# The turning of the gates behind the logits, in the experts stage of a fused metaformer layer

**Profile.** The page is one execution under the profiler, slowest core; times in us unless marked ns, Lnnn a source line. Parts: engine busy times, 40 slices in busy tenths (PEclk is TensorE's granted clock), DMA queues, the critical chain, the costliest instruction groups (busy, mean ns, idle before and its releaser), DMA issues. The chain is left out here.

```text
span 5857.4 us, 112536 instructions
## 1 busy us (share of the span) xinstructions
PE 5433.4 (93%) x31662; PEld 1941.6 (33%) x31662; DVE 4546.2 (78%) x11509; ACT 3744.8 (64%) x8085; POOL 3680.4 (63%) x6550
## 2 busy tenths in 40 slices
PE   5999998978999998969999989879999989789898
PEld 3222222443222223442222224332222234344443
DVE  6999996557999994559999975579999955477776
ACT  5777885336777883357778863267778843355555
POOL 5888884136888882148888851268888831366666
PEclk6999999987999999969999999979999999899889
DMA  3222221122222221122222211222222211111111
GB/s 73 42 42 42 43 42 41 49 60 44 43 42 43 42 43 43 42 67 43 43 43 42 42 42 43 52 56 43 42 42 42 43 41 48 37 47 47 40 39 33
DMA packets 330230, 262.75 MB, mean 45 GB/s; under 512 B 89744, under 2 KB 288208, under 8 KB 329680
## 3 DMA queue, kind: packets, MB, share of 16 engines
q1 hardware_dynamic: 329680, 256.35, 19.1%
HBM read 69.39 MB, written 50.33 MB: 20 GB/s over the span
## 5 line engine op out<-in xcount | busy, mean ns | idle before, releaser
L1105 DVE TENSOR_REDUCE mx<-ps 128x1 f32<-128x512 f32 x4096 | 2601.5, 685 | 256.4 <-PE ps L643 246.3
L910 ACT ACTIVATE work<-ps 128x512 f32<-128x512 f32 x4096 | 2232.6, 601 | 674.1 <-PE ps L635 654.7
L643 PE MATMUL ps<-work 64*128 64x512 f16 x4096 | 1576.9, 389 | 38.0 <-DMA work<-parts 30.6
L629 PE MATMUL ps<-work 64*128 64x512 f16 x4096 | 1234.2, 382 | 5.4 <-issue 4.4
L635 PE MATMUL ps<-work 64*128 64x512 f16 x4096 | 1216.7, 378 | 0.0
L1405 POOL TENSOR_TENSOR cv_acc<-cv_acc,cv_tmp 128x192 f32<-128x192 f32 (+1 forms) x1792 | 1127.8, 629 | 0.0
L1399 POOL TENSOR_SCALAR cv_tmp<-vT,cw 128x192 f32<-128x192 f32 (+1 forms) x2048 | 899.7, 442 | 319.9 <-POOL cv_acc L1405 319.9
L672 PE MATMUL ps<-work,vaug 128*20 128x512 f32 x8192 | 1080.6, 599 | 18.8 <-ACT o_sb L922 10.5
L973 ACT ACTIVATE work<-ps,cols 128x512 f32<-128x512 f32 x512 | 352.5, 688 | 757.9 <-PE ps L762 754.3
L1314 POOL TENSOR_TENSOR lnr<-mv,konst 128x4 f32<-128x4 f32 (+1 forms) x224 | 45.9, 205 | 1049.5 <-DVE mv L1055 1049.5
L629 PEld LDWEIGHTS ps<-work 64*128 64x128 f16 x4096 | 234.4, 94 | 1179.4 <-ACT work L910 867.2
(11 more groups left out here) (131 smaller groups left out, 7123.3 us busy)
## 6 DMA issues: line engine op xcount, KB each, us to landing
work<-parts SPq DMA_DIRECT2D x4096, 32.0 KB, 2.0
work<-in_x SPq DMA_DIRECT2D x128, 128.0 KB, 2.8
xn_scratch<-work SPq DMA_DIRECT2D x128, 128.0 KB, 2.4
imgT<-xn_scratch SPq DMA_DIRECT2D x128, 128.0 KB, 2.8
imgT<-in_x SPq DMA_DIRECT2D x128, 128.0 KB, 2.7
x_scratch<-imgT SPq DMA_DIRECT2D x128, 128.0 KB, 2.3
att<-x_scratch SPq DMA_DIRECT2D x32, 512.0 KB, 4.3
out<-work SPq DMA_DIRECT2D x32, 512.0 KB, 3.4
```

The source lines that it names most:

```text
L629: pe.matmul(a_bank(n), kcat[rows, t.T.q, h, P * i:P * i + P], qcat[rows, t.T.q, h, :], start=True, stop=False, tile_position=(HALF * odd, ...
L643: pe.matmul(v_bank(n), qcat[rows, win.q, mh, P * mi:P * mi + P], kcat[rows, win.q, mh, :], start=True, stop=True, tile_position=(HALF * od ...
L910: act.activation(probs[:, (U * t.nT + u) % PROBS, :], a_bank(n), ACT.Exp).then_inc(s_ae, 1)
L1105: dve.tensor_reduce(mx[:, win.q % 2, odd, 0, unit:unit + 1], v_bank(n), AX.X, ALU.max, negate=True) \
```

**Starting point.**

- time, median of 3 runs: 5864.52 us (5852.7 to 5874.89)
- the profiled execution: 5859.41 us, span 5857.4 us
- PE busy: 5433.4 us (93%)
- DVE, ACT, POOL busy: 4546.2 (78%), 3744.8 (64%), 3680.4 us (63%)
- experts stage: transposes of the gates start from 5066.5 to 5826.8 us

**Computes.**

```python
# t: the tokens; the layer norm goes ahead of the router and the experts
router_probs = softmax(x @ router_w + router_b)           # 8 experts
top_p, top_i = top_k(router_probs, 2)
top_p = top_p / sum(top_p)
expert_out = einsum('bnd,edc->bnec', x, expert_w) + expert_b
out = t + sum over the two picked experts of top_p * expert_out
```

**Modification.** On TensorE the transpose of the gates of `nxt`, with its waits, goes from between tiles 5 and 6 to behind the logits of `new`, ahead of tile 7. On ScalarE the copy of the turned gates goes from behind tile 5's scaling to behind tile 6's.

```diff
                 if cur:
                     experts([4, 5])
-                if nxt:
-                    pe.wait_ge(d_g, nxt.i + 2)
-                    pe.wait_ge(d_bi, 2 * nxt.i + 1)
-                    settle(pe)
-                    pe.transpose(DB[0:E * G8, 0:P], d_gate[:, nxt.k % 2, :, :].rearrange("p t e -> p (t e)"),
-                                 ident[:, :]).then_inc(d_gt, 1)
                 if cur:
                     experts([6])
                 if new:
                     pe.wait_ge(d_xt, 2 * new.i + 3)
                     pe.wait_ge(d_g, new.i + 1)
                     for t in range(G8):
                         mm = pe.matmul(DL[:, E * t:E * t + E], d_xT[:, new.k, t, :], d_rw, start=True, stop=True)
                     mm.then_inc(d_lg, 1)
+                if nxt:
+                    pe.wait_ge(d_g, nxt.i + 2)
+                    pe.wait_ge(d_bi, 2 * nxt.i + 1)
+                    settle(pe)
+                    pe.transpose(DB[0:E * G8, 0:P], d_gate[:, nxt.k % 2, :, :].rearrange("p t e -> p (t e)"),
+                                 ident[:, :]).then_inc(d_gt, 1)
                 if cur:
                     experts([7])
...
                 if cur:
-                    scale([4, 5])
+                    scale([4, 5, 6])
                 if nxt:
                     act.wait_ge(d_gt, nxt.i + 3)
                     act.wait_ge(d_bm, 2 * nxt.i + 1)
                     act.copy(d_gT, DB[0:E * G8, 0:P]).then_inc(d_gte, 1)
                 if cur:
-                    scale([6, 7])
+                    scale([7])
```

**Forecast.** The prediction took TensorE to set the experts stage's pace; from 5864.52 us, about 60 us of covered wait and up to 15 us from the clock gave 5790 us, range 5755 to 5840 us.

**Outcome.** Change in run time: -1.8%.

The changed kernel took 5754.4 us, the median of 4 runs (5753.66 to 5756.59), against 5860.6 us for the kernel before (4 runs, 5852.7 to 5874.89): a ratio of 0.9823, 95% interval 0.9803 to 0.9843. That is 106 us less. All of the gain lies in the experts stage: up to 5040 us the two traces have the same TensorE busy time, 4720.67 and 4721.13 us.

The account below looks back on a forecast made before the run.

Parts of the forecast that it names:

- The stop is covered by tile 6: TensorE, experts stage: tile 6's matmuls, 1.98 us at the high clock, run ahead of the gates' wait and cover nearly all.
- The covered wait was put at 1.9 us a step, 60 us: TensorE ahead of the gates' transpose: of 64.3 us waited over 32 steps, about 60 us would be saved.
- The clock was put at half a microsecond a step, 15 us: TensorE behind the gates' wait: with less idling the clock falls less often, saving up to 15 us in all.
- TensorE stops once in each step: Experts stage: TensorE's one stop per step is ahead of the gates' transpose, until VectorE ends the gating, 2.0 us.
- VectorE's waits for the experts shrink: VectorE, experts stage: tile 7 comes about 2 us earlier and shortens these waits, 135.6 us in all.
- The logits keep a part of the wait for the gates: TensorE's logits wait for the same gates, so the wait isn't wholly gone when gating is late; no size given.
- The next bound, steps of about 21 us by the chain from the moments through GpSimd's norm and ScalarE: Experts stage: moments, GpSimd's small norm, ScalarE's norm and scaling allow about 21 us steps against 24.5, sparing the gain.
- The opposite outcome, bias matmuls that wait for the late copy of the gates: TensorE, next step's bias: a 2.5 us stop would add 0.6 us a step, ending near 5885 us; no own chance.

**Why the direction was right, and where the 106 us came from.**

The main cause: TensorE no longer stands still ahead of tile 6, and so its clock stays up. In the kernel before it stopped for about 1.95 us in each of 32 steps until VectorE had the gates ready. In 21 of the 31 stops that it reached at the full clock, the granted clock behind it fell from 1.00 to 0.50, the lower of its two levels (1.2 and 2.4 GHz). With that wait alone put back into the changed kernel, the time was 5853.62 us, that of before (ratio 0.9999, 0.9985 to 1.0012), and the stage's clock 0.89 instead of 0.98. With the order of before and the stop filled by two matmuls that nobody reads, it was 5789.54 us against 5856.66: 67 us came back by keeping TensorE busy, though a step still hung on the gates and took 21.80 us, as the steps at the full clock had before. The rest, 35 us, is the length of the stop, as far as new waits did not take its place.

The page TensorE: Matmul & The Clock Gate of the Trainium skill, section "HAM oscillation — how this bites in real kernels", tells of a kernel whose matmuls pay for a throttled clock in every tile, since a wait of about 3 to 5 us for a DMA recurs there. The traces here agree in kind, with a shorter stop: 705.42 us of matmuls in the stage before, 638.07 us after, for the same work.

- **The stop is covered by tile 6: right.** The forecast had tile 6 start when VectorE has combined tile 4 and fill the 2.0 us that TensorE waits for the gates. In one step of the kernel before that combining ended at 5520.92 us, 1.55 us before the gates:

```profile
5520.58 0.34 DVE L1279 SCALAR_TENSOR_TENSOR imgT<-ps,work,imgT 128x128 f32<-128x128 f32 x1
```

After the change the turning (the transpose of the gates) waits 0.6 us in all, against 64.3. A kernel with the turning right behind tile 6, ahead of the logits, took 5753.64 us, so tile 6 alone does it.
- **The covered wait was put at 1.9 us a step, 60 us: too much.** This is the first step that failed: the length of a removed wait was taken for the gain of the step. At the full clock the step went from 21.80 to 20.58 us, 1.2 us, 38 us over 31 intervals; between the kernel with the filled stop and the changed kernel the times differ by 35 us. The idle time of TensorE in such a step fell from 2.16 us (21.80 less 19.64 busy) to 0.91 (20.58 less 19.67). New waits took the rest: TensorE waits for ScalarE's scaling twice in an ordinary step (0.21 and 0.60 us in the one shown). ScalarE comes to that scaling behind its own norm, ahead of which it waits for GpSimd's small norm, 63.5 us in the stage against 7.4 before:

```profile
5459.38 1.65 ACT L999 ACTIVATE work<-att,lnr 128x128 f32<-128x128 f32 x4 [2.16 <-POOL lnr L1320]
...
ACT work L999 <- POOL lnr L1320: 63.5, 30, 2.2
```

- **The clock was put at half a microsecond a step, 15 us: far too little.** This is the second step that failed, and the larger one: 67 us measured. The trace of the kernel before had shown clocks of 0.65 and 0.50 behind the stop, and a stage clock of 0.89, but the half microsecond wasn't worked out from them. It could have been: steps of 21.8 us without a fall stood beside steps of 23.5 to 28.4 with the same stop and the same work on the other engines, and the mean was 24.52 (760.2 us over 31). So the mean step lay 2.7 us above one at the full clock, 84 us in all. Of these, 9.2 us are waits at the return of the program's loop and about 75 us the low clock (683.67 us of TensorE's busy time over the 31, less 31 times 19.64).
- **The two errors partly cancelled, and this is luck.** 60 and 15 us were forecast, 35 to 38 and 67 measured; the forecast of 5790 us lay 36 us above the measured 5754.4.
- **TensorE stops once in each step: nearly right.** In six of the 32 steps before it stopped a second time, for 1.2 to 1.8 us at the bias matmuls behind the return of the loop, 9.2 us in all. The change left that stop in place (12.6 us).
- **VectorE's waits for the experts shrink: right,** from 135.6 to 38.3 us. The logits keep a part of the wait for the gates, as forecast, but a small one: 3.8 us in one step (9.4 us where the weight loads' waits are counted in).
- **The next bound, steps of about 21 us by the chain from the moments through GpSimd's norm and ScalarE, which would not eat the gain: the size about right, the rest not.** Steps take 20.6 us, a little less than this bound, and TensorE is busy for 19.67 of them. The new waits, 0.8 us of the covered 1.95 in such a step, are those of this chain.
- **The opposite outcome, bias matmuls that wait for the late copy of the gates: not seen.** They waited 0.4 us for it, once. With the copy put back to its old place ScalarE stood 90.7 us ahead of it and the time stayed at 5754.51 us.

**What to carry to other kernels.**

Where TensorE sets the pace, price a stop twice: by its length, less the waits that move up behind it, and by the matmuls that then run at the low clock, read from steps of the same kernel with and without the fall. Ready work moved ahead of a wait pays both; if none is at hand, useless matmuls in the stop price the clock alone, and here they paid by themselves. The Trainium skill states the ground of this in Perfetto Trace Analysis, section "Matmul Optimizations": matmuls should run back to back in batches, since the engine scales its power by its use. The kernel with the filled stop, 67 us faster with more work, agrees.

**What the runs showed that was not expected.**

- The same stop of about 1.95 us was followed by a fall of the clock in some steps and not in others: of the 31 stops for the gates that TensorE reached at the full clock in the kernel before, 10 had a granted clock of 1.00 in the 6 us behind them, the other 21 one of 0.57 to 0.72. What decides between them is open.
- The spread of the times went with the falls. The kernel before ran in 5839.58 to 5873.57 us over 13 runs, its fastest at a mean clock of 0.948 and its slowest at 0.940, and the one with the wait put back in 5847.26 to 5863.83 over 10; the changed kernel kept within 2.93 us and the one with the filled stop within 2.32 us, over 4 runs each.
- Every fourth step is still long after the change, 23.80 us in the one shown, at a clock of 0.93. There TensorE waits for VectorE at the bias of the loop's first step, and VectorE had stood 2.65 us ahead of that work with nothing in the profile that it waited for:

```profile
5329.65 0.69 DVE L1257 TENSOR_TENSOR work<-ps,att 128x512 f32<-128x512 f32 x1 [2.65 <-issue]
5330.40 1.54 PE L831 MATMUL ps<-work 64*128 64x512 f32 x2 [2.10 <-DVE work L1257]
5331.87 6.65 PE L822 MATMUL ps<-work,att 128*128 128x512 f32 x12
...
5495.21:5517.31 22.10, 19.53 (x63) 9.09 (x63) 18.12 (x71) 13.53 (x44) 16.18 (x25) 1.00 0.18 49
```

Three tiles take 6.65 us there, against 5.68 in an ordinary step of the same kernel. So the clock falls behind a stop at this place too: it did in five of the six steps with this stop, and in the other, the last row, it held at 1.00 and the step took 22.10 us. Why VectorE is late at that place was not tried.
